# Layer norm statistics: the bf16 cast of the residual goes from ScalarE to VectorE

### Which function is being tuned?

```python
def _layernorm(x, axis=-1, eps=1e-5):
    m = jnp.mean(x, axis=axis, keepdims=True)
    v = jnp.var(x, axis=axis, keepdims=True)
    return (x - m) / jnp.sqrt(v + eps)
...
    x = x + 0.5 * _L0_ffn_ref(_layernorm(x), ...)   # shared MLP and top 3 of 15 experts, computed densely
    x = x + _L0_attn_ref(_layernorm(x), ...)        # 16 heads of 64, keys within 32 positions
    x = x + 0.5 * _L0_ffn_ref(_layernorm(x), ...)
```

### What does the change do?

The cast of R into zT is taken out of ScalarE's loop and put ahead of VectorE's, for both halves and all 8 chunks, one semaphore increment per half. TensorE now waits for ScalarE's and VectorE's increments, and the later counts of the VectorE semaphore move up by 2.

```diff
-                dve1 = dve0 + 4 * nt
+                dve1 = dve0 + 2 + 4 * nt
...
                             for c in range(DC):
-                                s.copy(zT[:, c, c0:c0 + hw_w], R[:, c, c0:c0 + hw_w])
                                 mm = s.activation(gsq[:, c, 0:hw_w], R[:, c, c0:c0 + hw_w], AF.Square)
...
                             t.wait_ge(s_act.h, act0 + hw + 1)
+                            t.wait_ge(s_dve.h, dve0 + hw + 1)
...
                                 if gt >= 1:
-                                    t.wait_ge(s_dve.h, dve0 + 2 * gt)
+                                    t.wait_ge(s_dve.h, dve0 + 2 + 2 * gt)
...
                     @blk.vector
                     def _(v):
+                        for hw in range(2):
+                            c0 = cl0 + hw * hw_w
+                            for c in range(DC):
+                                mm = v.tensor_copy(zT[:, c, c0:c0 + hw_w], R[:, c, c0:c0 + hw_w])
+                                if c == DC - 1:
+                                    v.drain()
+                                    v.nop().then_inc(s_dve.h, 1)
                         gt = 0
                         for hw in range(2):
...
-                    s_dve.n += 4 * nt + 2
+                    s_dve.n += 4 * nt + 4
```

### What did one profiled run look like?

How to read it: one execution, slowest core, us unless ns; L and a number is a source line. 1 busy time by engine, 2 the same in 40 slices (tenths; PEclk the granted TensorE clock), 3 DMA queues, 4 the chain that set the end, 5 groups by cost and what they waited for, 6 DMA issues and landing times. The chain is left out here.

```text
span 5049.2 us, 55467 instructions; the slowest of 8 cores (5017.4 to 5049.2 us)
## 1 busy us (share of the span) xinstructions
PE 4271.5 (85%) x21809; PEld 1984.7 (39%) x21809; DVE 1494.4 (30%) x1694; ACT 929.4 (18%) x982; POOL 281.9 (6%) x184
## 2 busy tenths in 40 slices
PE   1099999999999999924676672399999999999998
PEld 0044444444444444402233230144444444444443
DVE  1612222222222222233332344422222222222222
ACT  3011111111111111121332332111111111111111
POOL 0200000000000000001220221000000000000000
PEclk8599999999999999967577666699999999999999
DMA  2132232222222223004223110322222222222221
GB/s 80 30 58 38 41 49 42 39 43 38 38 38 39 38 38 47 11 18 67 31 37 67 34 34 17 53 38 38 38 41 52 47 45 42 38 38 40 52 38 69
DMA packets 97077, 212.79 MB, mean 42 GB/s; under 512 B 3829, under 2 KB 3829, under 8 KB 94002
## 3 DMA queue, kind: packets, MB, share of 16 engines
q0 software_dynamic: 86192, 177.64, 21.4%
q1 hardware_dynamic: 10632, 31.61, 2.0%
HBM read 369.54 MB, written 8.57 MB: 75 GB/s over the span
## 5 line engine op out<-in xcount | busy, mean ns | idle before, releaser
L579 PE MATMUL ff_pA<-zT,ff_w 128*128 128x512 bf16 (+1 forms) x4608 | 958.7, 362 | 45.6 <-DMA ff_w<-sW 45.6
L601 PE MATMUL ff_pB<-ff_g,ff_w 128*128 128x512 bf16 (+1 forms) x4608 | 954.6, 361 | 0.0
L601 PE MATMUL ff_pA<-ff_g,ff_w 128*128 128x512 bf16 (+1 forms) x4608 | 954.5, 361 | 0.0
L579 PE MATMUL ff_pB<-zT,ff_w 128*128 128x512 bf16 (+1 forms) x4608 | 954.4, 361 | 0.0
L650 DVE TENSOR_TENSOR ff_g<-ff_r,ff_c 128x1024 bf16<-128x1024 bf16 (+1 forms) x480 | 340.3, 709 | 1415.5 <-ACT ff_r L636 1415.5
L636 ACT ACTIVATE ff_r<-ff_pA,eb1c 128x1024 bf16<-128x1024 f32 (+1 forms) x240 | 273.7, 1140 | 2303.5 <-PE ff_pA L579 2303.5
L579 PEld LDWEIGHTS ff_pA<-zT,ff_w 128*128 128x128 bf16 x4608 | 430.5, 98 | 532.4 <-issue 52.9
L579 PEld LDWEIGHTS ff_pB<-zT,ff_w 128*128 128x128 bf16 x4608 | 429.7, 98 | 483.0
L601 PEld LDWEIGHTS ff_pA<-ff_g,ff_w 128*128 128x128 bf16 x4608 | 428.3, 98 | 485.6 <-issue 4.6
L601 PEld LDWEIGHTS ff_pB<-ff_g,ff_w 128*128 128x128 bf16 x4608 | 427.8, 98 | 486.5 <-issue 6.1
L659 DVE TENSOR_TENSOR R<-ff_pA,R 128x1024 f32<-128x1024 f32 (+1 forms) x256 | 322.1, 1258 | 720.0 <-PE ff_pA L601 509.3
(11 more groups left out here) (132 smaller groups left out, 1832.2 us busy)
## 6 DMA issues: line engine op xcount, KB each, us to landing
ff_w<-eW POOLq DMA_DIRECT2D x60, 2048.0 KB, 15.8
ff_c<-scr_cwt SPq DMA_DIRECT2D x45, 256.0 KB, 3.6
ff_w<-sW POOLq DMA_DIRECT2D x4, 2048.0 KB, 23.9
at_wA<-WkT POOLq DMA_DIRECT2D x4, 2048.0 KB, 18.0
at_wB<-WvT POOLq DMA_DIRECT2D x4, 2048.0 KB, 28.0
at_wA<-WqT POOLq DMA_DIRECT2D x4, 2048.0 KB, 14.4
at_wB<-WoT POOLq DMA_DIRECT2D x4, 2048.0 KB, 15.0
R<-xT SPq DMA_DIRECT2D x1, 4352.0 KB
```

What stands on the lines that cost most here:

```text
L579: mm = t.matmul(bank[:, to:to + tn], wb[m1 % 3][:, c, dh * P:(dh + 1) * P], zT[:, c, cl0 + ho + to: cl0 + ho + to + tn], start=(c == 0), s ...
L601: mm = t.matmul(bank[:, to:to + tn], wb[m2 % 3][:, dh, do * P:(do + 1) * P], gbuf[:, dh, to:to + tn], start=(dh == 0), stop=last)
```

### How long did it take before?

| what | value |
|---|---|
| times of two runs | 5036.84 and 5792.15 us |
| the profiled execution | 5050.75 us |
| its span, slowest core | 5049.2 us |
| spans of the 8 cores | 5017.4 to 5049.2 us |
| mean granted TensorE clock | 0.906 to 0.909 |
| busy: TensorE matmul | 4271.5 us (85%) |
| busy: VectorE | 1494.4 us (30%) |
| busy: ScalarE | 929.4 us (18%) |
| busy: GpSimd | 281.9 us (6%) |

### Faster or slower?

Run time went down by 0.87%.

| | before | after |
|---|---|---|
| median of all runs | 5045.43 us (8 runs) | 4997.35 us (9 runs) |
| the profiled execution | 5050.75 us | 4997.52 us |
| its span, slowest core | 5049.2 us | 4996.0 us |
| mean span of its 8 cores | 5030.2 us | 4983.9 us |
| busy: ScalarE | 929.4 us | 882.0 us |

The ratio of after to before is 0.9913, 95% interval 0.9900 to 0.9926: the kernel is 0.9% faster, and within 2%. Against about 5040 us before, the ratio is 44 us (37 to 50).

A forecast was written before the change was run, and what follows sets the result against it. ScalarE, alternating cast and square, was taken to bound each layer norm half where the change acts. Removing its casts saves 4 x 8.1 + 2 x 7.6 = 47.6 us, from about 5040 to 4993 us, 8 in 10 between 4965 and 5025 us.

The forecast's parts named there:

- The size: Layer norm statistics, all three calls: 8 casts fewer on ScalarE per half, 4 x 8.1 + 2 x 7.6 = 47.6 us less.
- Both halves pay: Layer norm statistics: both halves are on the path, the second starting only after TensorE ends the first; 8.1 or 7.6 us each.
- The price of a cast on VectorE: Casts of R in the statistics: 0.64 us per 1088 columns, some 10.4 us for all 16, none on the path.
- The rival: VectorE's 16 casts at the two-input pass's price take 51 us, each call loses about 21 us, about 5105 us; held unlikely.
- the milder form of 1.1 ns: VectorE casts at 1.1 ns per element delay the first copy out some 4 us per call, leaving about 35 us gain.
- everything behind the squares moves up unchanged: After the statistics in each call: serial blocks all start earlier with their lengths unchanged, so no further term was added.

### Why was the prediction right?

The main cause: in each half of a layer norm's statistics TensorE waited for ScalarE, which cast and squared eight chunks in turn, at about 1.0 us for each cast and each square. The casts now run on VectorE, which was idle, so each half waits for eight squares (8.1 us) instead of eight pairs (16 us). TensorE's wait before the second half fell from 16.45 to 8.57 us. With one cast per square put back on ScalarE alone, and the casts on VectorE kept, the statistics of the three calls took 211.8 us again, as before the change; with the change they take 164.9 us.

**The size.** I expected 8 casts at 1.01 us in four halves and 7.6 us in two, in sum 47.6 us, and 4993 us. The three stretches fell by 46.9 us and the mean span of the cores by 46.3 us; the timed ratio of 0.9913 is 44 us (37 to 50), and the median 4997 us. Each term held to about 0.1 us: a half lost 7.99 us of ScalarE's work at 1088 columns (16.10 to 8.11) and 7.56 us at 1024, in sum 47.1 us.

**Both halves pay.** I held that the second half could not hide, since ScalarE starts it only when TensorE has ended the first. With the casts of the first half alone moved, the statistics took 20.1 us less, and the second half brought the other 26.8 us. The split was expected even, 23.4 us each; 1.7 us of the shortfall of 3.3 us is one tile in the third call that TensorE took at less than its full clock. Most of the rest is TensorE's first tiles, which took 1.1 us more in sum than in the change.

**The price of a cast on VectorE.** I took it from a one-input f32 pass (1.28 us for 2176 elements), 0.64 us for 1088. Eight casts took 5.18 us and each lasts 0.72 us with a part hidden in the next, so the pitch is (5.18 - 0.72) / 7 = 0.64 us. The Trainium skill, page "VectorE: DVE Perf Modes", section "Mode 2×_2P — use both read ports for one tensor", says that an operation with a single source and both ends in SBUF handles two results a cycle, at f32 too. With the VectorE clock of that page, section "Specifications", 0.96 GHz, an estimate is 1088 / 2 / 0.96 GHz = 0.57 us plus a fixed part. The trace agrees: 0.64 us, which leaves 0.07 us for the fixed part.

**The rival.** I gave the casts a way to cost time: a price like the two-input pass of 6.39 us, which would hold VectorE past TensorE's first tile. They did not run at that price: 0.64 us each, which is 0.6 ns per element, and so also below the milder form of 1.1 ns that I had priced at 4 us a call. But the mechanism is real: with three times the casts on VectorE, ScalarE as in the change, the first copy out came 15.9 us later in the first call and the whole gain was lost (ratio to before 1.0009). I had priced it at 51 us of casts and a loss of 21 us a call; that length was not run, but 31 us of casts made the statistics of call 1 2.6 us longer than before the change (75.2 against 72.6 us).

**What I left out.** I said that everything behind the squares moves up unchanged, and I gave the added wait no price. TensorE now starts 0.36 us after the last square of a second half instead of 0.26 us, and 0.25 us after that of a first half instead of 0.14 us, 0.6 us over the six halves. A half whose casts were still on ScalarE, but which had the added wait in front of it, showed 0.37 us too. With the 0.5 us by which my casts were too dear (47.6 against 47.1 us), less 0.4 us from a shorter pause of VectorE in call 1 (0.18 us instead of 0.60 us in front of its first pass over the sums; why is open), that makes the 0.7 us between the 47.6 us of the sum and the 46.9 us measured. TensorE's first tiles, from the first matmul to the first copy out, did not add to it: they took 5.05 to 6.30 us each before and 5.06 to 6.65 us after, depending on when within the tile the clock rose from half to full, but their sum over the calls is 35.9 us before and 35.8 us after. That these evened out is chance. I also did not foresee that a changed wait can move a clock: one tile took 1.7 us more with the casts of the first half alone moved, and with three times the casts the second tile of a call took 1.3 to 2.9 us more.

ScalarE and VectorE read the same f32 tensor R side by side, mostly different chunks of it at a time. ScalarE's pitch stayed at 1.0 us (8.11 us for eight), and VectorE took 5.17 to 5.18 us for eight casts both beside ScalarE and, in the run with three times the casts, while ScalarE was idle. The Trainium skill, page "Vector Engine (DVE) Microarchitecture Reference", section "Measured stream behaviour on trn2", states that the two engines, run concurrently on disjoint tiles, each keep their full rate. The traces agree, for two engines that read one tensor.

### What carries over to other kernels?

Where one engine does two independent passes over the same tile and a third engine waits for both, the passes are worth splitting over two engines, as long as the receiving engine has nothing to do in that stretch: look for its idle time in the timeline there, not at its share of the span. Then find the next thing that the receiving engine owes, and keep the moved work shorter than that. Here 10.5 us of casts had 5.3 us to spare before the first copy out in the first call, and 31 us of casts lost the whole gain. The size of such a gain is the removed pitch times the number of stops at which it ends the wait (48 casts at 1.0 us, 47 us), not the busy time of the stage.

### What did the runs show of the hardware?

- TensorE's clock went with what it had done just before. In these runs the tiles behind waits of 8.1 to 19.4 us began at half clock (512-column matmuls of 0.63 us), and the tiles behind waits of about 1.87 us ran at full clock (0.38 us). In the run with three times the casts, after 12.47 us idle, a tile with its copy out took 8.41 us instead of 5.48 us. So a wait newly put in front of a tile cost more than its own length there: 1.3 to 2.9 us more, over the cores and calls.
- In the run with the change in the first half alone, the second tile of call 3's second half fell to half clock again on all eight cores (mean 0.66 on the slowest) after only 2.22 us idle, behind a tile at a mean of 0.60. In the first half of the same call the second tile came after 1.87 us idle and ran at 1.00. The length of the wait before that half is not the reason: it was 15.70 us, and with ScalarE's time put back it was 15.70 us too and the second tile, after 1.87 us idle, ran at full clock. Whether the 0.35 us of longer idle tips it, or something else, was not isolated and stays open.
- An added semaphore wait in front of TensorE's work, already satisfied when the last square ended, made its start 0.11 us later (0.26 to 0.36 us after the last square; 0.14 to 0.25 us in the first halves).
- The one-input cast from f32 to bf16 took VectorE 0.64 us for 128x1088, ScalarE 1.0 us, each from one cast to the next: at the same work VectorE was 1.6 times as fast.
